# Narrow column tiles for three kinds of products, and a new order of a period, in a fused attention and mixture-of-experts kernel

### Which function is being tuned?

```python
# x (4, 1024, 256), ctx (4, 77, 256), mask (4, 77); 16 heads of 16
xn = layernorm(x)
q, k, v = xn @ Wq.T + bq, ctx @ Wk.T + bk, ctx @ Wv.T + bv
probs = softmax(where(mask, -inf, q @ k.T / 4))          # per head
x = x + (probs @ v) @ Wo.T + bo
t = layernorm(x).reshape(4096, 256)
idx, pmax = argmax and max of softmax(t @ Wr)            # 8 experts
# the first 640 tokens of each expert, in token order:
y = relu(t @ W1[idx]) @ W2[idx]                          # other tokens keep t, with factor 1
out = x + y * pmax
```

### What was edited?

- `natural_scores`: each product of 64 rows x 128 columns becomes four of 64 x 32. `query` and `project`: each product of 128 x 128 becomes four of 128 x 32. Operands and results are the same.
- The 8 natural pieces of a group are made in another order (`NAT_ORDER`: first those of the first half of the heads), so that the first four need only the first query.
- The order of a period on TensorE, with matching orders on VectorE and ScalarE, is new: queries, router products and projections stand beside weighted values, natural pieces beside scores. The inputs of the next groups are transposed at the end of the period, and six products that only kept TensorE busy, in the first period, are gone.
- The PSUM bank of several small results changes, and with it what the products wait for.

```diff
+NAT_ORDER = (0, 2, 4, 6, 1, 3, 5, 7)
 def query(g, m, c):
...
                 for k in range(KD):
-                    last = pe.matmul(bank[:, :], wq_sb[:, k, m * P:(m + 1) * P], xnT[g % 2][:, k, :],
-                                     start=(k == 0), stop=(k == KD - 1))
+                    for at in range(0, P, QUARTER):
+                        last = pe.matmul(bank[at:at + QUARTER, :], wq_sb[:, k, m * P + at:m * P + at + QUARTER], xnT[g % 2][:, k, :],
+                                         start=(k == 0), stop=(k == KD - 1))
 def natural_scores(g, i):
-                    last = pe.matmul(dst, qT[g % 2][of, m, j * P:(j + 1) * P],
-                                     kblk[of, b, m, :, :].rearrange("p (i r) k -> p i (r k)", i=2), start=True, stop=True)
+                    for at in range(0, P, QUARTER):
+                        last = pe.matmul(dst[at:at + QUARTER], qT[g % 2][of, m, j * P + at:j * P + at + QUARTER],
+                                         kblk[of, b, m, :, :].rearrange("p (i r) k -> p i (r k)", i=2), start=True, stop=True)
 def project(g, h, c):
...
-                        at = (2 * h + j) * P
-                        last = pe.matmul(bank[:, j * D:(j + 1) * D], attnC[g % 2][:, m, at:at + P],
-                                         wo_sb[:, m, :], start=(m == 0), stop=(m == KD - 1))
+                        for at in range(0, P, QUARTER):
+                            of = (2 * h + j) * P + at
+                            last = pe.matmul(bank[at:at + QUARTER, j * D:(j + 1) * D], attnC[g % 2][:, m, of:of + QUARTER],
+                                             wo_sb[:, m, :], start=(m == 0), stop=(m == KD - 1))
```

More of the change, by code:

```diff
@@ L220, in xattn_moe, with nat_banks, nat_heads, attn_bank @@
         wk = [ctx.enter_context(nc.psum_tensor(f"wk{i}", [P, 512], F32)) for i in range(2)]
-        def nat_banks(g, k):
-            if g > 0 or k % 3 == 2:
+        def nat_banks(g, i):
+            if g > 0 or i % 3 == 2:
                 return nat[:, :, :]
-            return tps[:, 2 * (k % 3):2 * (k % 3) + 2, :]
-        def nat_heads(g, k):
-            return nat_banks(g, k).rearrange("p s (i n) -> p (s i) n", i=2)[:, :, 0:2 * SK].rearrange("p g (r k) -> p g r k", r=2)
+            return tps[:, 2 * (i % 3):2 * (i % 3) + 2, :]
+        def nat_heads(g, i):
+            return nat_banks(g, i).rearrange("p s (i n) -> p (s i) n", i=2)[:, :, 0:2 * SK].rearrange("p g (r k) -> p g r k", r=2)
+        def attn_bank(g, r):
+            return wk[0] if g == LAST or r == ROUNDS - 1 else wk[1]
+        def query_bank(g, m):
+            return wk[1] if (g, m) in ((0, 0), (1, 0)) else wk[0]
+        def xnT_bank(g, k):
+            return wk[1 - k] if g < 3 else wk[k]
+        def router_bank(g):
+            return wk[1] if g == 1 else wk[0]
+        def logits_bank(g):
+            return nat[:, 1, :] if g < LAST - 1 else wk[1] if g < LAST else tps[:, 2, :]
+        def attn_logits_bank(g):
+            return wk[0] if g < LAST - 1 else nat[:, 0, :] if g < LAST else tps[:, 2, :]
+        def count_bank(g):
+            return wk[1] if g < LAST - 1 else wk[0]
+        def projected(g, h):
+            if g < LAST - 1:
+                return wk[h]
+            if g < LAST:
+                return tps[:, 3, :] if h else wk[1]
+            return tps[:, h, :]
         def values_bank(b):
@@ L715, in copy_maxT, with exponentials @@
                 act.copy(maxT[:, :], nat[:, 0, :]).then_inc(maxT_ready, 1)
-            def exponentials(g, r):
-                for i in range(2):
+            def exponentials(g, r, halves=range(2)):
+                for i in halves:
                     wait(act, scoresT_ps, 2 * (ROUNDS * g + r) + i + 1)
@@ L727, in copy_attn @@
                 wait(act, sums_loaded, 16 * ROUNDS * g)
-                act.copy(attnU[:, r, :], wk[1 if r == 3 and g < LAST else 0][:, :]).then_inc(attnU_ready, 1)
+                act.copy(attnU[:, r, :], attn_bank(g, r)[:, :]).then_inc(attnU_ready, 1)
             def copy_back(m):
@@ L766, in step @@
                         copy_xnT(2)
+                    copy_attn(c, 0)
                     if has(a):
                         bias_query(a, 0)
+                    exponentials(c, 2)
                     copy_attn(c, 1)
-                    exponentials(c, 2)
+                    exponentials(c, 3, (0,))
+                    if has(r):
+                        bias_logits(r)
+                    exponentials(c, 3, (1,))
+                    if c < 2:
+                        load_weights(c)
+                    copy_attn(c, 2)
+                    copy_attn(c, 3)
+                    copy_maxT(n)
                     if has(l):
                         copy_xnT(l)
[L773 to L780, removed]
             pipeline(step)
@@ L949, in first_norm, with row_maxima @@
                 last.then_inc(xn_ready, 1)
[L951 to L955, removed]
+            def row_maxima(g, i):
+                j, m = NAT_ORDER[i] // KD, NAT_ORDER[i] % KD
+                wait(dve, nat_ps, 2 * TPG * g + i + 1)
+                if i == 0:
                     wait(dve, pieces_ready, g)
-                dve.tensor_reduce(rowmax[:, j, :, m, :], nat_heads(g, k), AX.X, ALU.max).then_inc(rowmax_ready, 1)
+                dve.tensor_reduce(rowmax[:, j, :, m, :], nat_heads(g, i), AX.X, ALU.max).then_inc(rowmax_ready, 1)
             def split_maxima(g):
@@ L1129, in step @@
                 if has(c):
+                    if c == 0:
+                        first_norm(2)
+                    row_maxima(n, 0)
+                    if has(r):
+                        invert_sums(r)
                     if has(o):
@@ L1166, in step @@
                     if has(r):
+                        add_residual(r, 1)
                         take_logits(r)
+                    else:
+                        keep_router_products()
+                    if has(l):
+                        copy_xnT(l)
+                    if has(r):
                         choose(r)
-                        add_residual(r, 1)
                         second_stats(r, 0)
@@ L1349, in transpose_xn @@
                     wait(pe, kT_ready, KD)
-                elif k == 0:
[L1351 to L1357, removed]
+                elif g == 1:
+                    if k == 1:
+                        wait(pe, v_ready, B // 2)
+                    else:
+                        wait(pe, q_ready, KD)
+                elif g == 2:
+                    if k == 1:
+                        wait(pe, q_ready, KD * 1 + KD)
+                    else:
+                        wait(pe, u_ready, 2)
+                elif k == 0:
+                    wait(pe, attnU_ready, ROUNDS * (g - 2))
+                elif g == 3:
+                    wait(pe, wowr_ready, 2)
                 else:
-                    wait(pe, attnU_ready, ROUNDS * c + 2)
+                    wait(pe, x1_ready, 2 * (g - 3))
                 for j in range(TPG):
-                    last = pe.transpose(wk[1 - k][:, j * P:(j + 1) * P], xn[:, j, k * P:(k + 1) * P], ident[:, :])
+                    last = pe.transpose(xnT_bank(g, k)[:, j * P:(j + 1) * P], xn[:, j, k * P:(k + 1) * P], ident[:, :])
                 last.then_inc(xnT_ps, 1)
@@ L1370, in query @@
                         wait(pe, q_ready, KD * (g - 1) + KD)
[L1371 to L1375, removed]
+                elif g > 1:
+                    wait(pe, attnU_ready, ROUNDS * (g - 1))
+                    wait(pe, xnT_ready[0], min(g + 2, NG))
+                bank = query_bank(g, m)
                 for k in range(KD):
-                    last = pe.matmul(bank[:, :], wq_sb[:, k, m * P:(m + 1) * P], xnT[g % 2][:, k, :],
-                                     start=(k == 0), stop=(k == KD - 1))
+                    for at in range(0, P, QUARTER):
+                        last = pe.matmul(bank[at:at + QUARTER, :], wq_sb[:, k, m * P + at:m * P + at + QUARTER], xnT[g % 2][:, k, :],
+                                         start=(k == 0), stop=(k == KD - 1))
                 last.then_inc(q_ps, 1)
@@ L1418, in router_products @@
                 pe.wait_ge(woT_ready, 1)
+                wait(pe, attnU_ready, 3)
                 for m in range(KD):
@@ L1477, in weigh_values @@
                     wait(pe, v_ready, B if g // GPB > 1 else B // 2)
-                if r == 0:
-                    if g > 1:
+                if g == LAST or r in (1, 2):
+                    wait(pe, attnU_ready, ROUNDS * g + r)
+                elif r == 0:
+                    if g == 0:
+                        wait(pe, xnT_ready[0], 3)
+                    else:
+                        wait(pe, xnT_ready[1], min(g + 3, NG))
+                        wait(pe, x1_ready, 2 * (g - 1))
                         wait(pe, posm_ready, g - 1)
-                    elif g == 1:
-                        wait(pe, wowr_ready, 2)
-                    else:
-                        wait(pe, xnT_ready[1], 2)
```

(63 more changed lines are left out.)

184 lines of the change are left out of this document (75 added, 109 removed).

### What did one profiled run look like?

One profiled execution on the slowest core, in us unless ns is written; L12 is line 12 of the kernel. 1 busy time (PEld: TensorE's weight loads), 2 busy tenths in 40 slices (PEclk: granted clock), 3 DMA queues, 4 the chain that ended last, 5 costly groups with the idle time before them and its releaser, 6 DMA issues.

```text
span 489.8 us, 8154 instructions
## 1 busy us (share of the span) xinstructions
PE 459.0 (94%) x3010; PEld 311.9 (64%) x3010; DVE 209.7 (43%) x612; ACT 144.3 (29%) x208; POOL 189.5 (39%) x328
## 2 busy tenths in 40 slices
PE   6999899999999988798769999999999999999995
PEld 3444435353534433243527899999899899999894
DVE  5877546666665647472813131131231221313211
ACT  1135373636455555346203210110010010111000
POOL 5752734576864554828371411111011012031212
PEclk9999999999999999899979999999999999999999
DMA  6899847332525151514134340430520521543000
GB/s 194 241 256 213 229 142 241 105 138 77 189 67 197 60 180 67 187 52 137 51 111 140 132 135 11 160 113 12 181 83 22 191 71 56 200 145 125 8 21 13
DMA packets 49950, 60.66 MB, mean 124 GB/s; under 512 B 4802, under 2 KB 40617, under 8 KB 49904
## 3 DMA queue, kind: packets, MB, share of 16 engines
q1 hardware_dynamic: 42224, 47.49, 31.9%
q0 software_dynamic: 3456, 7.35, 4.3%
q10 hardware_dynamic: 4224, 5.21, 3.4%
HBM read 31.79 MB, written 26.62 MB: 119 GB/s over the span
## 4 chain that ended last, share of the span: by engine, by line
PE 83%; DVE 9%; issue 3%; DMA 2%; SPq 1%; POOL 1%; ACT 1%; ACTq 0%; DVEq 0%; POOLq 0%
PE tps L1746 11%; PE wk L1756 11%; PE tps L1766 11%; PE wk L1774 11%; PE nat L1444 8%; PE wk L1377 5%; PE wk L1502 5%; PE tps L1469 5%; PE wk L1554 5%; DVE rowmax L957 2%; PE nat L1784 2%; PE tps L1466 2%; PE wk L1361 1%; PE nat L1734 1%; DMA mask_u<-in_mask 1%
## 5 line engine op out<-in xcount | busy, mean ns | idle before, releaser
L680 POOL DMA_INDIRECT out_x<-attn_mem,dest x40 | 39.0, 975 | 183.3 <-DVE attn_mem L1288 180.6
L720 ACT ACTIVATE shared<-tps,mask_key 77x1024 f32<-77x1024 f32 x64 | 67.5, 1104 | 29.3 <-PE tps L1469 29.2
L957 DVE TENSOR_REDUCE rowmax<-nat 128x8 f32<-128x616 f32 x58 | 46.2, 797 | 50.0 <-PE nat L1444 50.0
L1756 PE MATMUL wk<-w_sb,shared 128*128 128x256 f32 x256 | 57.7, 380 | 0.0
L1746 PE MATMUL tps<-shared,w_sb 128*128 128x256 f32 x256 | 56.6, 380 | 0.8 <-ACT shared L828 0.8
L1766 PEld LDWEIGHTS tps<-shared,w_sb 128*128 128x128 f32 x480 | 56.0, 192 | 0.8
L1766 PE MATMUL tps<-shared,w_sb 128*128 128x128 f32 x480 | 56.0, 275 | 0.0
L1774 PE MATMUL wk<-w_sb,shared 128*128 128x256 f32 x240 | 54.3, 380 | 0.0
L1746 PEld LDWEIGHTS tps<-shared,w_sb 128*128 128x128 f32 x256 | 48.7, 190 | 7.4 <-issue 1.0
L1756 PEld LDWEIGHTS wk<-w_sb,shared 128*128 128x128 f32 x256 | 48.1, 191 | 6.1
L1444 PE MATMUL nat<-kblk,qT 64*128 64x308 f32 x232 | 46.3, 474 | 3.8 <-DVE rowmax L957 3.6
(11 more groups left out here) (205 smaller groups left out, 555.3 us busy)
## 6 DMA issues: line engine op xcount, KB each, us to landing
w_sb<-in_w SPq DMA_DIRECT2D x12, 1024.0 KB, 8.7
strips<-shared SPq DMA_DIRECT2D x28, 256.0 KB, 3.8
slot_rows<-zeros SPq DMA_DIRECT2D x1, 5340.0 KB, 32.0
x_sb<-slot_rows SPq DMA_DIRECT2D x7, 667.5 KB, 4.3
x_sb<-in_x SPq DMA_DIRECT2D x8, 512.0 KB, 9.4
w_sb<-in_w ACTq DMA_DIRECT2D x4, 1024.0 KB, 6.5
out_x<-base SPq DMA_DIRECT2D x8, 512.0 KB, 3.1
attn_mem<-strips SPq DMA_DIRECT2D x28, 128.0 KB
```

The source lines that it names most:

```text
L680: pool.indirect_dma_start(out_rows, bass.IndirectOffsetOnAxis(ap=dest[n % 2][:, c:c + 1], axis=0), y_sb[n % 2][:, c, :], None, bounds_chec ...
L720: act.activation(probsT[0:SK, r % 2, 2 * i:2 * i + 2, :], tps[0:SK, 2 * i:2 * i + 2, :], ACT.Exp, bias=mask_key[:, g // GPB:g // GPB + 1]) ...
L957: dve.tensor_reduce(rowmax[:, j, :, m, :], nat_heads(g, k), AX.X, ALU.max).then_inc(rowmax_ready, 1)
L1756: last = pe.matmul(wk[(SC * n + c) % 2][:, 0:D], hidden[:, f, c * P:(c + 1) * P], w2_sb[n % 2][:, f, :], start=(f == 0), stop=(f == FC - 1))
```

### How fast was the old version?

| what | value |
|---|---|
| time, median of 3 runs | 493.56 us (493.34 to 493.69) |
| the profiled execution | 491.57 us, its span 489.8 us |
| TensorE busy over the span | 459.0 us (94%), 3010 matmuls |
| VectorE, ScalarE, GpSimd busy | 209.7, 144.3, 189.5 us |
| chain that ended last: TensorE's share | 83% |
| of it natural scores, queries, weighted values, scores, projections | 8%, 5%, 5%, 5%, 5% |
| granted TensorE clock, mean | 0.987 |
| one projection (half a group) in the chain of a middle period | 1.91 to 1.94 us |

### What did the forecast say?

TensorE's own time was taken to bound a period: net 0.8 to 1.0 us each, about 5 us over five to six dense periods, plus 1 to 2 us from the start, giving 487.2 us, range 482.0 to 492.3 us.

### Did it help?

Faster: a run takes 1.3% less time than it did.

The kernel after took 485.78 us (median of 4 runs, 484.75 to 487.37) beside 493.62 us (493.34 to 493.73) before: a ratio of 0.9868, 95% interval 0.9828 to 0.9908. Timed again later beside other runs of before, it took 489.07 us (486.1 to 495.48, 12 runs) against 492.22 us: 0.9936, interval 0.9905 to 0.9967 (two of these 12 runs and one of the 23 of before were in the chip's slow state, and the ratio leaves them out). What the granted clock has to do with the difference of the two is in the fifth experiment.

What follows compares the result with a forecast made beforehand.

Steps and rivals of the forecast that it cites:

- the middle: In five to six dense periods, a net gain of 0.8 to 1.0 us each, about 5 us together.
- the first term: TensorE's products get shorter by 1.6 to 1.8 us a period, with a natural piece at about 0.62 us.
- The second: TensorE waits on VectorE: about 0.7 us before the third natural piece, 0.2 us for the normalisation before the router product.
- The place: VectorE's inversion and placement before the second maximum make TensorE wait between the second and third natural piece, about 0.7 us.
- That a neighbour of the same tiling costs nothing and another one 0.1 to 0.2 us: On TensorE, products after their own tiling lose 0.1 to 0.2 us each; coming from another tiling costs about 0.2 us.
- The last periods "are looser and give less": The last two periods are looser and give less than the 0.8 to 1.0 us of a dense period.
- The kept-warm products and the first group: The first period's kept-warm products and the first group's narrow pieces give another 1 to 2 us.

Runs made afterwards that it cites:

- the fifth experiment: The kernel after, unchanged, timed again beside the kernel before: 489.07 us against 492.22 us, ratio 0.9936.

### Why was the prediction right on the time and wrong on the middle?

**The time.** A fall from 493.6 to 487.2 us was forecast, within 482.0 to 492.3 us; 485.8 us was measured, and 489.1 us when the kernel was timed again. Both lie in the range. At like granted clock the change is worth some 3 to 5 us (484.75 and 485.78 us against 489.3 to 491.2 us at a mean clock of 0.991). The rest of the first difference, 7.8 us, probably goes with a further fall of the clock, of 2 to 4 us, which both kernels have in some executions and not in others: the runs of before at the first timing have no clock recorded, but at 493.3 to 493.7 us they lie where other runs of before with such a fall lie. Why it comes in one execution and not in the next stays open. So the forecast fall of 6.4 us lies above what the change is worth at like clock, and its nearness to the first measurement is in part luck.

**The main cause.** A period is counted from one copy of the transposed maxima to the next; seven lie between the first copy and the last, and the seventh is called the last full period. The gain is made by the new order at the two ends of the attention, above all in the last full period, where no products of later groups fill TensorE; the narrow tiles are what keeps the middle from losing it again. Before, TensorE waited there 1.6 us for the exponentials, 1.0 us for a maximum and 1.4 us for the normalisation (the last is 0.3 to 0.4 us where the clock stays up). With each weighting behind the next round's scores, these waits are 0.3 us or gone. With the new order and wide products that period took 23.0 us, after the whole change 22.56 us; in the old order it took 25.07 us with fillers added and 25.31 us with narrow products, both at full clock, and 27.63 us in the trace of before, with a fall of the clock in it. The first period fell from 29.64 to 27.96 us (28.77 us in a second trace of the kernel after, 26.77 us with the new order and wide products). In the dense middle the order alone costs: 25.95 us in period 5 with wide products against 25.31 us before (0.3 and 0.4 us more in the two beside it), and narrow tiles bring it to 25.25 us. At a mean clock of 0.991 the kernel before took 489.3 to 491.2 us, the order with wide products 487.26 to 488.04 us and the whole change 484.75 and 485.78 us (these at another time), so the order, and the tiles in that order, are worth about 2 us each or somewhat more; narrow tiles in the old order brought nothing (492.19 against 492.06 us). The periods account for some 3.3 us (1.7 and 2.5 us at the ends, 0.9 us lost between); what the change is worth beyond that isn't placed. With one natural piece moved ahead of the weighting that waited, in the last full period of the old order, the kernel stayed where it was within the noise (492.8 against 492.22 us), and the wait of 1.58 us went to the next weighting.

**The step that failed: the middle.** The prediction gave the dense periods 0.8 to 1.0 us each: 1.6 to 1.8 us less on TensorE, and 0.9 us back as waits, 0.7 us for a maximum and 0.2 us for the normalisation (the difference is 0.7 to 0.9 us and not 0.8 to 1.0). TensorE's busy time fell by 1.19 us a period (25.27 to 24.08), and the period by 0.06 us (25.31 to 25.25). So the first term was too large, mainly since a natural piece fell from 0.72 to 0.68 us and not to 0.62. The second was too small: TensorE waited 0.9 and 0.3 us, 1.2 us in all, and before the change hardly at all. The place was right. VectorE runs without a pause from the statistics of the second normalisation through the first maximum, the inversion and the placement to the second maximum, and TensorE waits for that, once in every period. With the inversion and the placement behind the second maximum, the same busy time (24.06 us) gave periods of 24.2 to 24.5 us: five periods together took 121.65 us in place of 127.80 us. Before the change they took 126.87 us.

**Periods 2 and 3.** They grew from 25.3 to 26.1 us, which was not forecast. The inversion waits for the sums, which come by a DMA. It stands between the first and the second maximum in both orders, but VectorE gets to it sooner in the new one: before it waited there 0.7 us in period 2 and not at all in period 3, after 2.9 and 0.9 us, with TensorE waiting for the maximum behind it. Chain of waits of the kernel after, period 3 (start, us, what):

```profile
83.83 0.60 ACT shared L755
...
84.45 5.48 DMA sums<-shared
...
89.95 0.94 DVE rsum L1003
```

With the inversion behind the second maximum, these two periods took 24.2 and 24.3 us.

**That a neighbour of the same tiling costs nothing and another one 0.1 to 0.2 us.** This part held, and it carried more than was said: narrow products in the old order left the time as it was (492.19 against 492.06 us), with only 0.28 us less busy time a period. A narrow query behind a weighting took 1.72 us, behind scores or natural pieces 1.86 us, and a wide one 1.91 us. The page "TensorEngine Tiling (Array Packing)" of the Trainium skill, in Key Properties, says that changing the tiling mode drains TensorE; the 0.14 us between the same narrow query in two places agrees with that.

**The last periods "are looser and give less".** The prediction said this of the last two periods. The first of them gave 0.2 us. In the last the opposite came: the most loosely filled period gave the most, because what it lost was waits, and the order took those away. The trace of before had them in plain sight, 3.9 us in one period, of which 1 us came with the fall of the clock.

**The kept-warm products and the first group.** What the six products that only kept TensorE busy and the first group's narrow pieces would give was put at 1 to 2 us; the first period gave 1.7 us in the two traces, and no run shows what part these had in it. The whole was right in size by luck: the gain of the last period (2.5 us at full clock) and the clock's share of the difference stood in for the 5 us that the dense periods were to give.

### What carries over to other kernels?

Narrow tiles pay by their neighbours: here they gave nothing in the old order and about 2 us in the new one, so look at the order together with the tiling. When the busiest engine gets faster, follow the queue of the engine that frees its buffers, stretch by stretch, since one that is busy for 60% of a period can still hold it by its order. And look first at the thinly filled periods at the start and end of a software pipeline, where waits were whole microseconds here.

### What did the runs show that was not expected?

- With four times as many products, a natural piece took 0.68 us and no longer than the wide one (0.72 us); instruction fetch grew from 28 to 38 packets, and the two waits that the profile puts down to issue near 40 us (0.8 and 1.0 us) are there with wide products in the same order too.
- The granted clock fell to half both behind an empty stretch (0.58 us busy of 2 us in the last period of before) and at about 60 us behind stretches that were 1.9 of 2 us busy. The wait of 1.6 us in the last period went with a fall in one trace and without it in another. "TensorE: Matmul & The Clock Gate" of the Trainium skill, in Part 1, calls the stretch at the lower clock at a kernel's start run-variable for one and the same kernel; here falls far behind the start vary too, which that sentence doesn't speak of (mean clocks from 0.978 to 0.991 in the runs of the kernel before).
